# Two-layer graph kernel: two chunks fewer on raw operands, three low parts on GpSimd, an earlier release of the accumulators, a preloaded sum in the tail

## What was changed

PLAIN stays 4 for the x2 branch; for the h branch only the first two chunks are raw (PLAIN_H = 2), and ScalarE and VectorE split the adjacency from chunk 2 on. The low parts of group 0 of h and of groups 0 and 1 of x2 are made by GpSimd instead of VectorE, and counted on a semaphore of their own. The normalised x goes through three buffers instead of two. At a block's end the rounded copy is made from the float32 copy instead of from the accumulator, and TensorE waits for the float32 copy alone. In the tail, x is added to the bias term of the last block during that block; TensorE puts this sum into the output accumulator by a product with the identity, adds the turned block by plain products, and VectorE makes one maximum with x of each half.

```diff
--- before.py
+++ after.py
@@ -82,6 +82,7 @@
 
 
     PLAIN = 4
+    PLAIN_H = 2
     WARM = 10
 
     FIRST_SLOT = 7
@@ -152,7 +153,7 @@
         more_raw = sb("more_raw", [P, CHUNKS - RAW_RING, PER_CHUNK * BLOCK])
         biased_y = node_b_new
         out_buf = [x0_new, normed]
-        normed_x = [normed, x0_new]
+        normed_x = [normed, x0_new, node_b_new]
 
         def long_ring(c):
 
@@ -209,6 +210,8 @@
         bm_added = sem("bm_added")
         x2_hi_ready = sem("x2_hi_ready")
         x2_lo_ready = sem("x2_lo_ready")
+        spare_lo = sem("spare_lo")
         shift_ready = sem("shift_ready")
         scale_ready = sem("scale_ready")
         w1b_done = sem("w1b_done")
@@ -245,6 +248,7 @@
         back_done = sem("back_done")
         biased = sem("biased")
         out_ready = sem("out_ready")
+        joined = sem("joined")
         out_stored = [sem(f"out_stored{n}") for n in range(2)]
 
         block = ctx.enter_context(nc.Block())
@@ -267,7 +271,10 @@
             def load_x2(g):
                 if g > QUARTERS:
 
-                    sp.wait_ge(x2_lo_ready, g - QUARTERS + 1)
+                    if g - QUARTERS == 1:
+                        sp.wait_ge(spare_lo, 2)
+                    else:
+                        sp.wait_ge(x2_lo_ready, g - QUARTERS - 1)
                     if (g - QUARTERS) * TILES // PER_CHUNK < PLAIN:
 
                         sp.wait_ge(chunk_used, (g - QUARTERS) * TILES // PER_CHUNK + 1)
@@ -277,7 +284,7 @@
 
             def load_pair(n):
 
-                sp.wait_ge(x2_lo_ready, BLOCKS - QUARTERS + n + 1)
+                sp.wait_ge(x2_lo_ready, BLOCKS - QUARTERS + n - 1)
                 sp.dma_start(x2_raw[:, n, :], pair_w[:, n * BLOCK:(n + 1) * BLOCK]).then_inc(pair_in[n], 16)
 
             sp.dma_start(adj_raw[:, FIRST_SLOT, :], first).then_inc(first_in, 16)
@@ -297,7 +304,7 @@
             load_chunk(0, 6)
 
             sp.wait_ge(normed_ready, 1)
-            sp.wait_ge(x2_lo_ready, 1)
+            sp.wait_ge(spare_lo, 1)
             sp.wait_ge(chunk_used, TILES // PER_CHUNK)
             load_chunk(0, FIRST_SLOT)
             load_x2(4)
@@ -387,12 +394,25 @@
 
         @block.gpsimd
         def _(pool):
+            def spare_x2_lo(g):
+                pool.wait_ge(x2_hi_ready, g + 1)
+                nc.gpsimd.tensor_tensor(x2_lo[:, tiles_of(g), :], x2_group(g), x2_hi[:, tiles_of(g), :].bitcast(F32),
+                                        ALU.subtract).then_inc(spare_lo, 1)
+            def spare_h_lo(g):
+                pool.wait_ge(h_hi_ready, g + 1)
+                nc.gpsimd.tensor_tensor(h_lo[:, tiles_of(g), :], normed_x[g % len(normed_x)][:],
+                                        h_hi[:, tiles_of(g), :].bitcast(F32), ALU.subtract).then_inc(spare_lo, 1)
             nc.gpsimd.memset(ln_eps[:], LN_EPS).then_inc(consts, 1)
             nc.gpsimd.memset(ident[:], 0.0).then_inc(consts, 1)
             pool.wait_ge(consts, 2)
             nc.gpsimd.affine_select(out=ident[:], in_=ident[:], compare_op=ALU.not_equal, fill=1.0, base=0,
                                     pattern=[[-1, P]], channel_multiplier=1).then_inc(consts, 1)
 
+            spare_x2_lo(0)
+            spare_x2_lo(1)
+            spare_h_lo(0)
 
             pool.wait_ge(x_in[len(X_LOADS) - 1], 16)
             pool.dma_start(small[:], small_w).then_inc(small_in, 16)
@@ -449,7 +469,11 @@
                 else:
 
                     sc.wait_ge(chunk_used, (b + 1) * CHUNKS)
-                take_act((acc_h, acc_x2)[br][:], br, ACT.Copy, scale=rows[:, D + br:D + br + 1])
+                nc.scalar.activation(act_f32[:, br, :], (acc_h, acc_x2)[br][:], ACT.Copy,
+                                     scale=rows[:, D + br:D + br + 1]).then_inc(act_f32_ready[br], 1)
+                sc.wait_ge(act_f32_ready[br], b * (LAYERS + 1) + 1)
+                nc.scalar.activation(act_hi[:, br, :], act_f32[:, br, :], ACT.Copy).then_inc(act_hi_ready[br], 1)
 
             def mlp_relu(b, layer):
                 for br in range(BRANCHES):
@@ -507,7 +531,7 @@
 
             sc.wait_ge(consts, 3)
 
-            nc.scalar.activation(spare[:, 0:1], ln_eps[:], ACT.Sqrt).then_inc(hi_ready, PLAIN)
+            nc.scalar.activation(spare[:, 0:1], ln_eps[:], ACT.Sqrt).then_inc(hi_ready, PLAIN_H)
 
             def x2_hi_part(g):
                 if g == 0:
@@ -519,15 +543,18 @@
             def normalize_x(g):
 
                 sc.wait_ge(shift_ready, BATCH_OF[g] + 1)
-                if g >= 2:
-                    sc.wait_ge(h_lo_ready, g - 1)
-                if 0 <= g - 2 < PLAIN * PER_CHUNK // TILES:
-                    sc.wait_ge(chunk_used, (g - 1) * TILES // PER_CHUNK)
+                old = g - len(normed_x)
+                if old >= 0:
+                    if old == 0:
+                        sc.wait_ge(spare_lo, 3)
+                    else:
+                        sc.wait_ge(h_lo_ready, old)
+                if 0 <= old < PLAIN_H * PER_CHUNK // TILES:
+                    sc.wait_ge(chunk_used, (old + 1) * TILES // PER_CHUNK)
                 for j in range(TILES):
                     col = slice(g * TILES + j, g * TILES + j + 1)
-                    done = nc.scalar.activation(normed_x[g % 2][:, j, :], x_tile(g * TILES + j), ACT.Relu,
+                    done = nc.scalar.activation(normed_x[g % len(normed_x)][:, j, :], x_tile(g * TILES + j), ACT.Relu,
                                                 bias=shift[:, col], scale=rstd[:, col])
                 done.then_inc(normed_ready, 1)
 
@@ -537,7 +564,7 @@
 
             def h_round(g):
                 sc.wait_ge(normed_ready, g + 1)
-                nc.scalar.activation(h_hi[:, tiles_of(g), :], normed_x[g % 2][:], ACT.Copy).then_inc(h_hi_ready, 1)
+                nc.scalar.activation(h_hi[:, tiles_of(g), :], normed_x[g % len(normed_x)][:], ACT.Copy).then_inc(h_hi_ready, 1)
 
             def pair_hi_part(n):
                 sc.wait_ge(pair_in[n], 16)
@@ -554,7 +581,7 @@
                 sc.wait_ge(w1b_done, 1)
                 nc.scalar.activation(aux_w[:, 0:D], bank[2][:, 0:D], ACT.Copy).then_inc(aux_w_ready, 1)
 
-            work = plan([(4, lambda: x2_hi_part(2)), (4, lambda: h_hi_part(2)), (5, lambda: x2_hi_part(3)),
+            work = plan([(2, lambda: root(2, batch_tiles(2))), (3, lambda: x2_hi_part(2)), (4, lambda: h_hi_part(2)), (5, lambda: x2_hi_part(3)),
                          (6, lambda: h_hi_part(3)), (6, lambda: root(3, batch_tiles(3))), (7, lambda: x2_hi_part(4)),
                          (8, lambda: h_hi_part(4)), (9, lambda: x2_hi_part(5)), (9, lambda: root(4, batch_tiles(4))),
                          (10, lambda: h_hi_part(5)), (11, lambda: x2_hi_part(6)), (12, lambda: h_hi_part(6)),
@@ -566,9 +593,8 @@
             root(1, batch_tiles(1))
             x2_hi_part(1)
             h_hi_part(1)
-            root(2, batch_tiles(2))
-            for c in range(PLAIN, CHUNKS):
-                adj_hi_part(0, c, held=c >= RING + PLAIN)
+            for c in range(PLAIN_H, CHUNKS):
+                adj_hi_part(0, c, held=c >= RING + PLAIN_H)
                 for step in work.get(c, []):
                     step()
 
@@ -779,7 +805,7 @@
             nc.vector.memset(spare[:, 1:2], 0.0).then_inc(bank_weighed, 1)
             nc.vector.memset(spare[:, 2:3], 0.0).then_inc(out_ready, 1)
             nc.vector.memset(spare[:, 5:6], 0.0).then_inc(y_ready, 1)
-            nc.vector.memset(spare[:, 6:7], 0.0).then_inc(lo_ready, PLAIN)
+            nc.vector.memset(spare[:, 6:7], 0.0).then_inc(lo_ready, PLAIN_H)
             for parity in range(2):
                 nc.vector.memset(spare[:, 3 + parity:4 + parity], 0.0).then_inc(out_stored[parity], 16)
 
@@ -812,7 +838,7 @@
 
             def h_lo_part(g):
                 ve.wait_ge(h_hi_ready, g + 1)
-                nc.vector.scalar_tensor_tensor(h_lo[:, tiles_of(g), :], normed_x[g % 2][:], 0.0,
+                nc.vector.scalar_tensor_tensor(h_lo[:, tiles_of(g), :], normed_x[g % len(normed_x)][:], 0.0,
                                                h_hi[:, tiles_of(g), :].bitcast(F32), ALU.max,
                                                ALU.subtract).then_inc(h_lo_ready, 1)
 
@@ -826,7 +852,8 @@
                 nc.vector.tensor_tensor(square_lo[:], square_raw, square_hi[:].bitcast(F32),
                                         ALU.subtract).then_inc(square_lo_ready, 1)
 
-            work = plan([(4, lambda: x2_lo_part(2)), (4, lambda: h_lo_part(2)),
+            work = plan([(2, lambda: x_scale(2)), (3, lambda: x2_lo_part(2)),
+                         (4, lambda: h_lo_part(2)),
                          (4, lambda: x_halves(4)), (4, lambda: x_halves(5)), (5, lambda: x_moments(3)),
                          (5, lambda: x2_lo_part(3)), (6, lambda: h_lo_part(3)), (6, lambda: x_scale(3)),
                          (7, lambda: x2_lo_part(4)), (7, lambda: x_halves(6)), (8, lambda: h_lo_part(4)),
@@ -837,19 +864,15 @@
             x_halves(0)
             x_moments(0)
```

(50 more changed lines are left out.)

## The computation

```python
h = jnp.maximum(_layernorm(x), 0.0)
# layer 0, two branches (x1 = h and x2) over the same 4096 x 4096 adjacency
def conv(x, a, eps, W, b):
    ax = a @ x
    h = ax + (1.0 + eps[0]) * ax
    for i in range(3):
        h = relu(h @ W[i].T + b[i])
    return h
x = x + concatenate((conv(h, adj, eps1, W1, b1), conv(x2, adj, eps2, W2, b2)), axis=1) @ Wm.T + bm
# layer 1
h = jnp.maximum(_layernorm(x), 0.0)
node = h @ W1                                   # 4096 x 16
y = einsum('nk,nkf->nf', node, einsum('nc,kcf->nkf', h, W2))
out = x + relu(adj @ y + node @ b)
```

## The kernel as it stood

| what | value |
|---|---|
| median of 3 runs | 688.69 us (688.54 to 689.23) |
| the profiled execution's own time | 688.68 us |
| its span | 687.0 us |
| TensorE (PE) busy | 680.7 us, 99% |
| VectorE (DVE) busy | 556.9 us, 81% |
| ScalarE (ACT) busy | 390.8 us, 57% |
| GpSimd (POOL) busy | 13.8 us, 2% |
| chain that ended last | PE 98%, DMA 1% |

### Profiler output for the unedited kernel

The page is one execution under the profiler, slowest core; times in us unless marked ns, Lnnn a source line. Parts: engine busy times, 40 slices in busy tenths (PEclk is TensorE's granted clock), DMA queues, the critical chain, the costliest instruction groups (busy, mean ns, idle before and its releaser), DMA issues.

```text
span 687.0 us, 9978 instructions
## 1 busy us (share of the span) xinstructions
PE 680.7 (99%) x3094; PEld 560.9 (82%) x3094; DVE 556.9 (81%) x1079; ACT 390.8 (57%) x536; POOL 13.8 (2%) x35
## 2 busy tenths in 40 slices
PE   8999999999999999999999999999999999999997
PEld 5788888888888888888888888888888888888885
DVE  6986679569866966886697679679988999999996
ACT  5887433641653364245427433753886767777774
POOL 0100000000000000000000000000001000000000
PEclk9999999999999999999999999999999999999999
DMA  8995443453345245434524543595689989999961
GB/s 331 397 368 180 164 150 116 165 179 115 122 154 182 92 153 161 144 120 155 183 95 149 171 146 111 176 295 170 218 318 413 336 308 326 412 409 410 409 265 31
DMA packets 47546, 151.15 MB, mean 220 GB/s; under 512 B 5104, under 2 KB 9360, under 8 KB 47520
## 3 DMA queue, kind: packets, MB, share of 16 engines
q1 hardware_dynamic: 46144, 146.56, 59.9%
q0 software_dynamic: 1376, 4.29, 1.7%
HBM read 144.54 MB, written 6.29 MB: 220 GB/s over the span
## 4 chain that ended last, share of the span: by engine, by line
PE 98%; DMA 1%; DVE 0%; ACT 0%; issue 0%; SPq 0%; ACTq 0%; DVEq 0%
PE bank L949 29%; PE bank L951 29%; PE bank L950 29%; PE bank L1005 2%; PE bank L1044 2%; PE bank L994 2%; PE bank L992 2%; PE bank L991 2%; PE bank L1019 1%; DMA adj_raw<-adj_t 1%; PE bank L1012 1%; PE bank L1106 0%; DVE node_b_new L934 0%; DVE normed L939 0%; ACT act_f L441 0%; ACT act_hi L443 0%
## 5 line engine op out<-in xcount | busy, mean ns | idle before, releaser
L651 DVE TENSOR_TENSOR adj_lo<-adj_raw,adj_hi 128x1024 fp32r<-128x1024 f32 x220 | 264.6, 1221 | 42.1 <-ACT adj_hi L427 39.2
L427 ACT ACTIVATE adj_hi<-adj_raw 128x1024 fp32r<-128x1024 f32 x188 | 198.0, 1063 | 156.2 <-PE bank L951 154.0
L949 PE MATMUL bank<-adj_hi,h_hi 128*128 128x512 f32 x504 | 199.3, 396 | 0.1
L951 PE MATMUL bank<-adj_hi,h_lo 128*128 128x512 f32 x504 | 196.3, 390 | 0.0
L950 PE MATMUL bank<-adj_lo,h_hi 128*128 128x512 f32 x504 | 196.2, 389 | 0.0
L951 PEld LDWEIGHTS bank<-adj_hi,h_lo 128*128 128x128 f32 x504 | 94.6, 188 | 20.0
L949 PEld LDWEIGHTS bank<-adj_hi,h_hi 128*128 128x128 f32 x504 | 94.7, 188 | 19.6 <-ACT act_hi L443 0.5
L950 PEld LDWEIGHTS bank<-adj_lo,h_hi 128*128 128x128 f32 x504 | 94.7, 188 | 18.5
L949 PE MATMUL bank<-adj_hi,x_hi 128*128 128x512 f32 x248 | 97.0, 391 | 0.0
L951 PE MATMUL bank<-adj_hi,x_lo 128*128 128x512 f32 x248 | 96.5, 389 | 0.0
L950 PE MATMUL bank<-adj_lo,x_hi 128*128 128x512 f32 x248 | 96.5, 389 | 0.0
(11 more groups left out here) (114 smaller groups left out, 572.5 us busy)
## 6 DMA issues: line engine op xcount, KB each, us to landing
adj_raw<-adj_t SPq DMA_DIRECT2D x224, 512.0 KB, 4.4
more_raw<-adj_t SPq DMA_DIRECT2D x32, 512.0 KB, 9.2
x_kept<-x_new POOLq DMA_DIRECT2D x8, 256.0 KB, 2.8
node_b_kept<-node_b_new POOLq DMA_DIRECT2D x8, 256.0 KB, 3.2
x<-x_kept SPq DMA_DIRECT2D x8, 256.0 KB, 4.0
node_b<-node_b_kept SPq DMA_DIRECT2D x8, 256.0 KB, 5.2
staged<-x SPq DMA_DIRECT2D x7, 256.0 KB, 10.1
y<-x SPq DMA_DIRECT2D x3, 512.0 KB, 11.3
```

What stands on the lines that cost most here:

```text
L427: nc.scalar.activation(adj_hi[:, c % RING, :], adj_raw[:, c % RAW_RING, :], ACT.Copy).then_inc(hi_ready, 1)
L651: nc.vector.tensor_tensor(adj_lo[:, c % RING, :], adj_raw[:, c % RAW_RING, :] if raw is None else raw, adj_hi[:, c % RING, :].bitcast(F32) ...
L949: nc.tensor.matmul(acc, hi, right_hi, start=start, stop=False)
L951: return nc.tensor.matmul(acc, lo, right_hi, start=False, stop=stop)
```

## On the chip

Change in run time: +0.31%.

| | before | changed |
|---|---|---|
| median | 689.20 us (8 runs, 688.54 to 689.35) | 691.12 us (8 runs, 690.97 to 691.33) |
| span of the profiled execution | 687.0 us | 689.4 us |
| ratio | | 1.0031, 95% interval 1.0021 to 1.0040 |
| first copy out of an accumulator (end of the first block) | 52.03 us | 55.39 us |
| start of the last adjacency product | 681.48 us | 684.44 us |

The changed kernel is slower, by 1.9 us in the medians and 2.4 us in the spans. The two differ because the profiled execution of the kernel before (688.68 us) is one of its three quickest of eight; the other five lie 0.5 us higher. The time was predicted at 688.4 us and the upper bound was 689.8. The table splits the 2.4 us: the first block comes 3.36 us late, 0.40 us of it is back by the last product (2.96), and the tail gives back 0.56 us.

The account below looks back on a forecast made before the run. The prediction took TensorE, busy for 99% of the span, to set the time. Its terms, +0.8 (start) - 0.4 (edges) - 0.65 (tail) = -0.25 us, gave 688.4 us, range 687.0 to 689.8.

Parts of the forecast that it names:

- Less 3 x 0.68 that GpSimd takes over: At the start: splitting chunks 2 and 3 adds 2 x 1.21 us to VectorE, GpSimd takes 3 x 0.68 away, net +0.4 us.
- GpSimd's three operations are wanted only much later: At the start: the results of the three operations moved to GpSimd are needed only much later; no size given.
- The start 0.8 us later: First block: low parts of chunks 3 and 5 come near 17.9 and 23.1 us, so TensorE runs 0.8 us later.
- TensorE's saving of 0.7 us: At the start, h branch: two plain chunks instead of four leave TensorE 0.7 us less work.
- The counter-case: At the start: GpSimd slows VectorE's statistics, splits of chunks 2 to 5 fall 2.5 us further behind, near 691.0 us; slower 0.13.
- The block edges: TensorE waited 0.5 us for rounded activations at one edge only; waiting for the unrounded copy gives back 0.4 us.
- The tail: Before the last store: VectorE operations and hops save 0.95 us, TensorE's preloads and plain products return about 0.3, net -0.65 us.

## Looking back

### Why the prediction was wrong

The prediction was 688.4 us, a small gain inside 0.2%; the measured time was 691.12 us, 0.31% slower. The main cause is GpSimd: while it makes a low part from two SBUF tensors (1.27 us each), a VectorE operation with two SBUF inputs that comes up stands still until it ends. Three operations of 0.16 us in the layer norm's chain took 1.09, 1.24 and 1.19 us, 3.04 us of standing still in all. With GpSimd's operations cut to one column (the rest of these low parts left at zero) and nothing else of the schedule changed, the kernel took 688.01 us, 3.1 us less than the changed kernel's 691.12, and the first block ended 3.06 us sooner. The kernel before took 689.20 us beside the changed kernel and 688.86 beside this run; by the ratios to it (1.0031 and 0.9986) the difference is 3.1 us as well.

- **"Less 3 x 0.68 that GpSimd takes over", net +0.4 us of VectorE work.** This is the step that failed: it counted the move as pure relief. The work did leave VectorE, but 2.04 us were saved and 3.04 us of standing still came in their place, in the chain that TensorE's first operands hang on. At the end of the first block the relief was worth 0.9 us (53.23 us with the low parts on VectorE, 52.33 with hardly any work for them) and the standing still cost 3.06. With the three low parts back on VectorE at their old time the kernel took 688.77 us (ratio 0.9997), 2.35 us faster than with GpSimd. Moving them to GpSimd in the otherwise unchanged kernel cost 0.17% (690.07 us). "GpSimd's three operations are wanted only much later" was true of their results and beside the point: their running time did the harm. The Trainium skill states this rule ("SBUF — State Buffer", section "Who interferes with whom"): a VectorE instruction with two SBUF inputs contends with a GpSimd instruction that reads SBUF, and the one that comes second waits for the whole of the other, while one with at most one SBUF input, outside the modes that use two ports, does not. The traces agree: two-input operations stretched to 1.09 to 1.24 us, row statistics with one input kept 1.64 us for eight beside a running GpSimd operation.
- **The start 0.8 us later, from the earlier split.** Mechanism right, size too high. The forecast assumed that GpSimd takes the low parts at no cost; the run nearest to that, with GpSimd's operations cut to one column, ended the first block 0.30 us later than before. The low part of chunk 5, which sets this, was expected near 23.1 us and ended at 22.64, and TensorE started on it at 22.69 against 22.53 before. With the low parts on VectorE the loss was 1.2 us, with GpSimd 3.36 us. TensorE's saving of 0.7 us for two raw chunks less brought nothing in any of them, because TensorE meets VectorE's low part at chunk 5. (The durations named for this saving, 3.60 us for a raw pair and 1.39 for a split chunk, give 0.8 us; from start to start a raw pair took 3.43 and a split chunk 1.36 us, which gives 0.7.)
- **The counter-case.** The sentence on the other side named this mechanism loosely, GpSimd slowing the statistics and the splits falling behind by 2.5 us more, and its 691.0 us is close to what was measured. That closeness is partly luck: the statistics were not slowed, the fall behind was 3.06 us and not 2.5, the start without it 0.30 and not 0.8, and the starting value of 688.69 us was 0.5 below the median of eight runs. Slower had a chance of 0.13 and 691.0 lay outside the range. By the runs it deserved more: the chain from the statistics to the scale is made almost wholly of two-input operations, VectorE is busy in it but for the 0.3 us of each square root on ScalarE, and the roundings that release GpSimd fall inside it.
- **The block edges, 0.4 us back.** Right. In the changed kernel the delay fell from 3.36 us at the end of the first block to 2.96 us at the last product. With edge and tail changed alone the gap at the first edge fell from 0.47 to 0.23 us and the step behind it from 0.34 to 0.23.
- **The tail, 0.65 us back.** Right within 0.1: 5.52 us from the last adjacency product to the end became 4.96. Edge and tail alone gave 688.25 us, ratio 0.9987 (0.9978 to 0.9996), a gain of 0.9 us by the spans and 0.6 us by the medians; in the changed kernel it is buried under the start.

The sum in measured terms: +0.30 (earlier split) + 3.06 (GpSimd) - 0.40 (edges) - 0.56 (tail) = +2.4 us, the difference of the spans (687.0 and 689.4).

What stays open: row statistics were the only one-input operations that ran beside one of GpSimd's subtractions, so that the number of inputs decides, and not another difference between the operations, is shown for this one kind and otherwise rests on the page. A GpSimd operation that only writes was never run beside VectorE's chain, nor was a place tried for the three low parts where VectorE runs nothing with two SBUF inputs.

### What to carry to other kernels

Before work goes to GpSimd, look at what VectorE runs at that moment. If it is a chain of two-input operations on SBUF, and that chain is on the path, expect each GpSimd operation with two SBUF inputs to cost the rest of its own duration, however small the VectorE operation is. Here 1.27 us on GpSimd relieved VectorE of 0.68 us and stopped it for about 1.0 us. If the work must go there, start it beside one-input operations and off the path: delayed past both scale chains, where only the first of the three operations ran beside the row statistics, they cost 1.5 us less (689.65 us). That is still 0.9 us more than with the work left on VectorE (688.77 us).

### What the runs showed of the hardware

- GpSimd took 1.27 us for a 128x512 float32 subtraction that VectorE makes in 0.68 us, and 0.19 us for one column of it.
- The stall depends on the kind of the VectorE operation: TENSOR_TENSOR and SCALAR_TENSOR_TENSOR on 128x4 or 128x8 went from 0.16 or 0.17 to as much as 1.25 us, eight BATCH_NORM_STATS2 kept 1.64 us, and four of them, overlapped at their end by GpSimd's first operation, kept 0.87.
- Between two GpSimd operations that follow each other, VectorE's waiting operation got through, once alone (11.60 to 12.84 us in the changed kernel) and once with one more of 0.16 us behind it (at 13.60 in the run with GpSimd behind the scale chains). The next one then stood still again. GpSimd's own durations stayed at 1.26 to 1.29 us.
